# An adaLN transformer block on one core: probabilities turned entries first, the sinks' product cut in three, and the shared expert's last gate and up columns in one pass

**Trace summary.** The page is one execution under the profiler, slowest core; times in us unless marked ns, Lnnn a source line. Parts: engine busy times, 40 slices in busy tenths (PEclk is TensorE's granted clock), DMA queues, the critical chain, the costliest instruction groups (busy, mean ns, idle before and its releaser), DMA issues. The chain is left out here.

```text
span 1277.7 us, 24457 instructions
## 1 busy us (share of the span) xinstructions
PE 1169.1 (92%) x7460; PEld 1004.3 (79%) x7460; DVE 977.0 (76%) x2525; ACT 891.4 (70%) x3221; POOL 556.4 (44%) x532
## 2 busy tenths in 40 slices
PE   4969999999999999999999999998679997799990
PEld 3858888888888888888888888887458876788880
DVE  6477888888888888888887877884776558777773
ACT  3468998989998989998988998886323335344440
POOL 3143434344444444434333434442137744566671
PEclk8779999999999999999999999999889999999995
DMA  8062111111111111111102000010005548577778
GB/s 276 1 178 72 44 29 37 28 32 35 38 32 37 28 31 36 35 35 38 27 20 68 1 1 2 1 40 36 9 5 177 181 144 246 97 119 119 121 115 279
DMA packets 74447, 90.99 MB, mean 71 GB/s; under 512 B 14609, under 2 KB 66161, under 8 KB 73969
## 3 DMA queue, kind: packets, MB, share of 16 engines
q1 hardware_dynamic: 59152, 68.02, 17.5%
q0 software_dynamic: 14448, 19.31, 9.0%
q10 hardware_dynamic: 720, 2.10, 0.4%
HBM read 65.91 MB, written 40.66 MB: 83 GB/s over the span
## 5 line engine op out<-in xcount | busy, mean ns | idle before, releaser
L670 ACT ACTIVATE prob<-psum,nmx,rstd_q 128x256 f32<-128x256 f32 (+16 forms) x512 | 242.6, 513 | 0.3 <-DVE nmx L876 0.3
L1170 POOL TENSOR_TENSOR prob<-prob,inv 128x512 f32<-128x512 f32 x64 | 85.9, 1342 | 221.8 <-DVE inv L889 221.8
L1179 POOL TENSOR_TENSOR rstd<-ms_eps,half_const 128x4 f32<-128x4 f32 x64 | 91.7, 1433 | 172.2 <-DVE ms_eps L843 172.2
L435 PE MATMUL psum<-w_split,h_now 128*128 128x512 f32 x384 | 159.2, 415 | 4.4 <-DVE h_now L947 4.4
L1698 POOL DMA_INDIRECT acc<-y_out,xs_t x79 | 124.7, 1578 | 85.3 <-DVE y_out L1941 58.8
L437 PE MATMUL psum<-w_split,h_now 128*128 128x512 f32 x384 | 153.6, 400 | 0.0
L649 ACT ACTIVATE squares<-qk_tok 128x128 f32<-128x128 f32 x512 | 152.8, 309 | 0.7 <-DVE qk_tok L836 0.4
L436 PE MATMUL psum<-w_split,h_now 128*128 128x512 f32 x384 | 153.0, 399 | 0.0
L494 PE MATMUL psum<-probT,v_ring 128*128 128x128 f32 x1024 | 129.5, 280 | 2.1 <-ACT probT L691 2.0
L494 PEld LDWEIGHTS psum<-probT,v_ring 128*128 128x128 f32 x1024 | 119.1, 191 | 9.2 <-issue 3.1
L670 ACT ACTIVATION_READ_ACCUMULATOR prob<-psum,nmx,rstd_q 128x1 f32 x512 | 117.6, 230 | 0.0
(11 more groups left out here) (329 smaller groups left out, 3628.8 us busy)
## 6 DMA issues: line engine op xcount, KB each, us to landing
xs<-in_pads SPq DMA_DIRECT2D x45, 273.0 KB, 3.3
xs_t<-xs SPq DMA_DIRECT2D x79, 136.5 KB, 2.6
w_stage<-in_w_groups SPq DMA_DIRECT2D x48, 96.0 KB, 1.9
acc<-in_pads SPq DMA_DIRECT2D x2, 2176.0 KB, 14.4
w_ex<-in_w_ex SPq DMA_DIRECT2D x9, 480.0 KB, 9.4
stage<-in_w_ex SPq DMA_DIRECT2D x7, 608.0 KB, 4.5
sh_raw<-in_w_sh SPq DMA_DIRECT2D x1, 2304.0 KB, 8.7
x_acc<-in_x SPq DMA_DIRECT2D x2, 1024.0 KB, 7.1
```

The source lines that it names most:

```text
L435: t.matmul(out, lhs[1], rhs[0], start=start, stop=free, skip_group_check=free)
L670: ins = a.activation(prob[:, h, lo + to:hi + to], psum[:, SC_BANK + h, lo:hi], ACT.Exp, bias=nmx[:, c, h:h + 1], scale=rstd_q[:, h:h + 1], ...
L1170: g.tensor_tensor(prob[:, heads, at], prob[:, heads, at], bc(inv[:, 0, heads], 2, 2 * P), ALU.mult).then_inc(s["prob_ready"], 1)
L1179: g.tensor_tensor(rstd[:, 0, :], ms_eps[:, 0, :], half_const[:, 0:HG], ALU.pow).then_inc(s["rstd_ready"], 1)
```

**Timings so far.**

| what | value |
|---|---|
| time, median of 3 runs | 1277.35 us (1276.26 to 1277.74) |
| the profiled execution | 1279.45 us, span 1277.7 us |
| TensorE busy | 1169.1 us (92%) |
| VectorE busy | 977.0 us (76%) |
| ScalarE busy | 891.4 us (70%) |
| GpSimd busy | 556.4 us (44%) |
| mean granted TensorE clock | 0.963 of full speed |

**Computes.**

```python
# x: 2048 tokens x 256; 16 heads of 128; adaLN modulation (sa, ca, ga, sb, cb, gb)
h = _layernorm(x) * (1 + ca) + sa
# attention, twice over the same rotated queries
q = rope(rmsnorm(h @ Wq + bq))
# (a) 128 pooled entries (one per 16 tokens), causal, plus one sink per head
attn = softmax(concat([q @ ck.T, q . sink_k]))
ctx_c = attn[..., :C] @ cv + attn[..., C:] * sink_v
# (b) a window of 128 tokens back
ctx_l = softmax(masked(q @ lk.T)) @ lv
x = x + ga * (0.5 * (ctx_c + ctx_l) @ Wo + bo)
h = _layernorm(x) * (1 + cb) + sb
# router: the best 4 of 16 experts (width 176) for each token, and a shared expert of width 704
routed = sum over the 4 experts of comb * ((silu(h @ w_gate[e]) * (h @ w_up[e])) @ w_down[e])
shared = (silu(h @ sh_gate) * (h @ sh_up)) @ sh_down
x = x + gb * (routed + sigmoid(h @ sh_gate_w) * shared)
```

**Change tried.**

- The probabilities are turned in the order entries, window block 0, window block 1, and the entries are turned before the last head's scores. The context product takes the entries first, and its low part last. VectorE forms the entries' low part ahead of `low_h`.
- The sinks' product is cut: eight heads before the last unit's probabilities are turned, four heads after its context, four after its output. The last unit's window block 0 is turned into a score bank, so that the sum stays in its bank. VectorE's evacuation and gating of the sinks' sum move from before the last unit's inverses into the second block, after `norm(0)`; `last_tile` and the split of the router weights move behind `norm(1)`.
- In the shared expert's sixth column block (`joint`) the 64 real up columns stand where the gate's zero columns were: one set of six products gives both, the six of up are left out, and the element-wise work takes gate from lanes 0 to 63 and up from lanes 64 to 127. The down weights' rows are moved accordingly.

```diff
--- before.py
+++ after.py
@@ -280,7 +280,12 @@
         t_banks = (K_BANK, Q_BANK, T_BANK)
-        t_order = (0, 1, 2)
+        t_order = (2, 0, 1)
+
+        def turn_bank(u, c):
+
+            return SC_BANK if u == NU - 1 and c == 0 else t_banks[c]
+
         NPRE = NU - NT
@@ -462,23 +467,25 @@
                 def turn_probs(u, parts, nxt2=True):
-                    pe.wait_ge(s["prob_ready"], u + 1)
-                    pe.wait_ge(s["prob_own"], u + 1)
-                    if nxt2:
+                    if parts[0] == 2:
+                        pe.wait_ge(s["ent_prob"], u + 1)
+                        pe.wait_ge(s["sinks_placed"], sinks_to(u))
+                    else:
+                        pe.wait_ge(s["prob_ready"], u + 1)
+                        pe.wait_ge(s["prob_own"], u + 1)
+                    if nxt2 and parts[0] != 2:
                         pe.wait_ge(s["qk_biased"], u + 3)
                     for c in parts:
-                        if c == 2:
-                            pe.wait_ge(s["ent_prob"], u + 1)
-                            pe.wait_ge(s["sinks_placed"], sinks_to(u))
                         lo, n = (LC if c == 2 else c * P), P
                         for h in range(HG):
-                            ins = t.transpose(psum[0:n, t_banks[c], h * P:(h + 1) * P], prob[:, h, lo:lo + n], ident[:])
+                            ins = t.transpose(psum[0:n, turn_bank(u, c), h * P:(h + 1) * P], prob[:, h, lo:lo + n], ident[:])
                         ins.then_inc(s["p_turned"], 1)
...
                     pe.wait_ge(s["v_out"], u + 1)
+                    pe.wait_ge(s["p_ready"], 3 * u + 1)
                     if nxt2:
@@ -488,15 +495,14 @@
                         cvs = [cv_split[:, part, :] for part in (0, 1, 0)]
+                    t.matmul(psum[:, V_BANK, :], cvs[0], ent[0], start=True, stop=True)
+                    if not paired(u):
+                        t.matmul(psum[:, V_BANK, :], cvs[1], ent[0], start=False, stop=True, skip_group_check=True)
                     for c in range(2):
-                        pe.wait_ge(s["p_ready"], 3 * u + 1 + c)
+                        pe.wait_ge(s["p_ready"], 3 * u + 2 + c)
                         for h in range(HG):
                             t.matmul(psum[:, V_BANK, h * P:(h + 1) * P], v_ring[:, slot_of_v(u, c), h * HD:(h + 1) * HD], probT[:, c, h, :],
-                                     start=(c == 0 and h == 0), stop=True, skip_group_check=True)
-                    pe.wait_ge(s["p_ready"], 3 * u + 3)
-                    t.matmul(psum[:, V_BANK, :], cvs[0], ent[0], start=False, stop=True, skip_group_check=True)
-                    if not paired(u):
-                        t.matmul(psum[:, V_BANK, :], cvs[1], ent[0], start=False, stop=True, skip_group_check=True)
+                                     start=False, stop=True, skip_group_check=True)
                     pe.wait_ge(s["p_low"], u + 1)
@@ -514,9 +520,12 @@
                 def step(u, prev=True, nxt=True, nxt2=True, weights=True, outs=True):
-                    score(u, range(HG))
+                    score(u, range(HG - 1))
                     if prev:
-                        turn_probs(u - 1, t_order, nxt)
+                        turn_probs(u - 1, t_order[:1], nxt)
+                    score(u, (HG - 1,))
+                    if prev:
+                        turn_probs(u - 1, t_order[1:], nxt)
                         context(u - 1, nxt)
@@ -527,12 +536,13 @@
-                def sink_shares():
+                def sink_shares(lo, hi):
                     pe.wait_ge(s["sv_set"], 1)
-                    for h in range(NH):
+                    for h in range(lo, hi):
                         ins = t.matmul(psum[:, K_BANK, 0:HID], sv_bias[:, h, :], wo_raw[:, h, :], start=(h == 0), stop=(h == NH - 1))
-                    ins.then_inc(s["sv_used"], 1)
+                    if hi == NH:
+                        ins.then_inc(s["sv_used"], 1)
@@ -619,11 +629,13 @@
                 run_steps(step)
-                sink_shares()
-                pe.wait_ge(s["sink_sum"], 2)
-                turn_probs(NU - 1, t_order, False)
+                sink_shares(0, NH // 2)
+                turn_probs(NU - 1, t_order[:1], False)
+                turn_probs(NU - 1, t_order[1:], False)
                 context(NU - 1, False)
+                sink_shares(NH // 2, NH - HG)
                 output(NU - 1, False)
+                sink_shares(NH - HG, NH)
@@ -688,7 +700,7 @@
                         to = probT_ent[:, 0, :, :] if c == 2 else probT[:, c, :, :]
-                        a.copy(to.rearrange("p h t -> p (h t)"), psum[:, t_banks[c], :]).then_inc(s["p_ready"], 1)
+                        a.copy(to.rearrange("p h t -> p (h t)"), psum[:, turn_bank(u, c), :]).then_inc(s["p_ready"], 1)
@@ -933,7 +945,7 @@
-                    dve.wait_ge(s["p_ready"], 3 * u + 3)
+                    dve.wait_ge(s["p_ready"], 3 * u + 1)
                     v.tensor_tensor(probT_ent[:, 1, :, :].rearrange("p h t -> p (h t)"), psum[:, T_BANK, :],
@@ -987,10 +999,10 @@
                         rotate_add(u + 1)
+                    if prev:
+                        low_probs(u - 1)
                     if nxt2:
                         low_h(u + 2)
-                    if prev:
-                        low_probs(u - 1)
                     if outs:
@@ -1017,17 +1029,6 @@
                     v.tensor_copy(sv_bias.rearrange("p h t -> p (h t)")[:, 0:(NH - 1) * (P + 1) + 1:P + 1], sink_vT).then_inc(s["sv_set"], 1)
-
-                def sink_evac():
-
-                    dve.wait_ge(s["sv_used"], 1)
-                    dve.wait_ge(s["sink_sum"], 1)
-                    v.scalar_tensor_tensor(sink_out[:], psum[:, K_BANK, 0:HID], 0.5, sink_out[:], ALU.mult, ALU.add).then_inc(s["sink_sum"], 1)
-
-                def sink_gate():
-
-                    dve.wait_ge(s["sink_sum"], 2)
-                    v.tensor_tensor(sink_out[:], sink_out[:], gates[:, 0, :], ALU.mult).then_inc(s["sink_sum"], 1)
@@ -1150,10 +1151,8 @@
                 run_steps(step)
-                sink_evac()
                 inverses(NU - 1)
                 keep_sink(NU - 1)
-                sink_gate()
                 low_probs(NU - 1)
@@ -1234,6 +1233,7 @@
                 pool.wait_ge(s["cv_on"], 1)
+                pool.wait_ge(keys_low, 1)
                 for n in (1, 0):
@@ -1354,6 +1354,14 @@
                 return ins
+
+            def joint(g):
+
+                return g % NSH == NSH - 1
+
+            def lanes(g):
+
+                return slice(P // 2 if joint(g) else 0, P)
@@ -1419,19 +1427,20 @@
                     t = nc.tensor
-                    t.transpose(psum[0:NH + 1, 0, 0:P], sink_prob[:], ident[:]).then_inc(f["sp_turned"], 1)
+                    t.transpose(psum[0:NH + 1, 2, 0:P], sink_prob[:], ident[:]).then_inc(f["sp_turned"], 1)
                     pe.wait_ge(f["spT_ready"], 1)
+                    pe.wait_ge(s["sink_sum"], 3)
                     t.matmul(psum[:, 1, 0:HID], spT[:], sink_out[0:NH + 1, :], start=True, stop=True).then_inc(f["acc_step"], 1)
...
+                        pe.wait_ge(f["rt_split"], 1)
                         pe.wait_ge(f["h2T_ready"], n + 1)
...
-                    pe.wait_ge(f["rt_split"], 1)
                     for n in range(NTG):
@@ -1465,6 +1474,8 @@
                         for m, bank, done in ((0, G_BANK, "gate_done"), (1, U_BANK, "up_done")):
+                            if m == 1 and joint(g):
+                                continue
                             for k in range(KH):
@@ -1576,7 +1587,7 @@
                     act.wait_ge(f["sp_turned"], 1)
-                    a.copy(spT[:], psum[0:NH + 1, 0, 0:P]).then_inc(f["spT_ready"], 1)
+                    a.copy(spT[:], psum[0:NH + 1, 2, 0:P]).then_inc(f["spT_ready"], 1)
                     act.wait_ge(s["sh_early"], 16)
@@ -1607,14 +1618,14 @@
                             act.wait_ge(f["su_done"], g - 1)
-                        a.activation(silu[:, g % 2, :], psum[:, G_BANK + g % 2, :], ACT.Silu).then_inc(f["silu_done"], 1)
+                        a.activation(silu[lanes(g), g % 2, :], psum[0:P // 2 if joint(g) else P, G_BANK + g % 2, :], ACT.Silu).then_inc(f["silu_done"], 1)
...
                             act.wait_ge(f["down_done"], g - 1)
-                        a.copy(act_split[:, g % 2, 0, :], su[:, g % 2, :]).then_inc(f["act_high"], 1)
+                        a.copy(act_split[lanes(g), g % 2, 0, :], su[lanes(g), g % 2, :]).then_inc(f["act_high"], 1)
@@ -1744,26 +1755,35 @@
                     norm(0)
-                    last_tile()
-                    dve.wait_ge(f["rt_high"], 1)
-                    v.tensor_tensor(w_rt_split[:, 1, 0:KH * EG], w_rt[:], w_rt_split[:, 0, 0:KH * EG].bitcast(F32), ALU.subtract).then_inc(f["rt_split"], 1)
+                    dve.wait_ge(s["sv_used"], 1)
+                    dve.wait_ge(s["sink_sum"], 1)
```

(28 more changed lines are left out.)

**Effect.** The kernel now needs 0.67% less time.

The changed kernel takes 1269.6 us (median of 6 runs, 1265.4 to 1272.9) beside 1277.95 us before (6 runs); the ratio is 0.9933, with a 95% interval of 0.9908 to 0.9958.

The account below looks back on a forecast made before the run. The prediction put the gain at the end of attention, where VectorE waits 6.15 us for the whole sinks' product. Its terms 3.0 + 0.3 (joint pass) + 0.3 (order) = 3.6 us gave 1273.8 us, range 1270.0 to 1276.8.

Parts of the forecast that it names:

- the gain of the order: In the 64 attention steps, turning the entries first takes perhaps 0.3 us of the context's wait for turned probabilities.
- the idle time ahead of the context product: In the 64 attention steps, the context waited 2.0 us in all for turned probabilities.
- GpSimd's chain: In the attention steps, it releases the next turn anyway, so turning the entries first gains only perhaps 0.3 us.
- The end of attention: Last unit's inverses wait for half the sinks' product, 3.5 us; context and output about 5.7 us earlier, 3.0 us net.
- GpSimd's root: Between normalisations: reciprocal root of 1.91 us, now hidden only by a 1.2 us subtraction, costs 0.5 us.
- The joint pass: Shared expert: removes 24 products of about 0.23 us, 5.5 us, but hardly any shows; 0.3 us counted.
- The feared way to a slower kernel: Entries' turn waits for GpSimd's sinks, 0.12 us in each of 64 steps, 7.7 us: 1281.4 us; chance of slower 0.08.

**Why the forecast fell short: the gain of the order was sized by the wrong wait.**

- **The main cause of the measured 8.4 us is VectorE's place in each attention step.** With the new turning order alone the 59 steps in the middle took 747.0 us and not 752.5 us, 5.5 us less. In the old order VectorE waited in its queue for the last of the three blocks of probabilities that ScalarE copies out of PSUM, the entries (0.53 us in one step read in detail), and then split the output weights beside an instruction of GpSimd, 0.67 us and not 0.22 us. So it came 0.85 us later in that step to the context's low part; TensorE's output product then waited 0.04 us and took 0.05 us longer, on average over the 59 steps. Moving VectorE's split of the output weights behind the context's low part, with the turning order untouched, took the same 0.09 us out of each step and left the 59 steps 4.5 us shorter.
- **Wait and slowed split belong together.** The last 13 of these steps have no such split; VectorE waited for the entries there too (0.50 us on average, 0.47 us in the steps ahead), and the output product lost nothing. Whether the wait with a split of 0.22 us behind it would cost anything was not tried.
- **The prediction gave the order 0.3 us, and this is the term that failed.** It took the idle time ahead of the context product on the page (2.1 us in all) as the bound of what the order could give, and held that GpSimd's chain releases the next turn anyway. That idle time did vanish, but the gain came at another product, the output: 5.3 us in the 59 steps. A wait of 0.04 us a step carries no bracket in the timeline; it shows only in the lengths from one phase's start to the next.
- **The added GpSimd wait was overlooked.** The change holds back two GpSimd additions in the prologue. Before, they ran beside VectorE's first two rotations of the pooled keys, which took 1.16 and 1.29 us for 32 columns and 0.19 us each with the wait. Together that is 2.1 us, which the forecast put at nothing. With the wait alone, VectorE's first read of the pooled keys' product came 5.50 us before the first scores and not 7.53 to 7.58 us, and the kernel took 1277.47 us beside 1280.92 us (ratio 0.998, 0.9965 to 0.9994). In the profiled pair the first scores came 3.4 us earlier; the other 1.3 us lie ahead of that stretch, where executions of one kernel differ by more. The Trainium skill has the rule in "SBUF — State Buffer", section "Who interferes with whom": a VectorE instruction with two inputs in SBUF contends with a GpSimd instruction that reads SBUF. This trace agrees, with 1.16 us against 0.19 us.
- **The end of attention came as forecast.** The forecast cut the sinks' product so that the last inverses need not wait for all of it, and counted 3.0 us net. Measured from the last scores to the shared expert's first element-wise product it is 3.4 us (62.59 to 59.19 us); GpSimd's root held VectorE for 0.52 us, where 0.5 us was reckoned. That stretch differs between executions, though: from the last scores to the 24th element-wise product it took 167.0 to 170.1 us in the four executions with the old end and 165.1 to 165.8 us in the four with the new one, 3.0 us less in the mean. No run undid this part of the change alone.
- **The joint pass gains nothing in its stage, close to the 0.3 us forecast, but costs afterwards.** In the shared expert's sixth column block it does gate and up with one set of products. These 24 products fewer left the distance from the first to the 24th element-wise product as it was (105.88 us with the joint pass undone, 106.03 us with it): beside a weight split TensorE waited 1.30 us for VectorE in their place. Behind the stage the routed experts were 2.1 us later by their sixth addition, in both executions with the joint pass against six without. The first addition, which waits for a store, came 0.6 to 1.7 us later; TensorE waited 2.50 and 2.94 us for rows and not 0.73 to 1.36 us, and ran on at half clock for a while. The forecast had no term for this. What makes the store later stays open.
- **The sum:** -2.1 (prologue) - 0.9 (first three steps) - 5.5 (the 59 steps) - 3.0 (end of attention) + 2.1 (routed start) = -9.4 us. The routed tiles behind the sixth took 2.2 us longer in the mean of the two executions with the joint pass, which two executions can't tell from chance; with it the sum is -7.2 us. The measured 8.4 us less lies between, and the ratio's interval, 0.9908 to 0.9958, is 5.4 to 11.8 us. The forecast had nothing for the prologue, -0.3 for the order in all steps, -3.0 for the end of attention, -0.3 for the joint pass in its own stage and nothing behind it.
- **The feared way to a slower kernel**, the entries' turn waiting for GpSimd's sinks ahead of the last head, did not come: scores and turns together took 3.541 us a step, 0.14 us less than before, and the context 0.13 us more.

**What to carry to other kernels.**

Where an engine runs its own queue in a fixed order, ask of each reordering which later instruction in each queue comes forward, not only which wait disappears. When a step repeats 60 times, measure its phases from start to start: 0.09 us a step was 5.3 us, and no bracket and no idle row showed it. Read a diff for its small lines too; one added wait was worth 2.1 us, and products saved on a busy engine were worth nothing where it then waited for another engine, and the stage behind fell 2.1 us back.

**What the runs showed of the hardware that was not expected.**

- The place of the first scores varies between executions by more than most changes: 63.94 and 68.42 us in two executions of the kernel without the joint pass, 67.20 and 68.87 us in two of the changed one. From VectorE's first read of the pooled keys' product on it is 5.50 us in all four. Ahead of it TensorE's granted clock was 0.74 to 0.79 from 55 to 60 us in the two executions that reached the scores at 64 us (the other is the kernel before with the added GpSimd wait), and 0.50, the lower level, in the others. The times of these single executions therefore say less than the stretches of their traces do.
- A VectorE product of 32 columns took 1.16 and 1.29 us beside two GpSimd additions of 2.64 us together, six times its 0.19 us. In the attention step VectorE's split of 64 columns took 0.67 us beside GpSimd's scaling of `qk_rot` (which started at 463.41 us and took 1.04 us), and 0.22 us when it came at another time.
